# The coefficients' spectrum taken before the last projection instead of after it, in the prologue of a Toeplitz-mixer and slot-MoE kernel

**Profile.** The page is one execution under the profiler, slowest core; times in us unless marked ns, Lnnn a source line. Parts: engine busy times, 40 slices in busy tenths (PEclk is TensorE's granted clock), DMA queues, the critical chain, the costliest instruction groups (busy, mean ns, idle before and its releaser), DMA issues. The chain is left out here.

```text
span 297.0 us, 7161 instructions
## 1 busy us (share of the span) xinstructions
PE 279.4 (94%) x2205; PEld 245.2 (83%) x2205; DVE 234.6 (79%) x601; ACT 162.6 (55%) x391; POOL 172.8 (58%) x234
## 2 busy tenths in 40 slices
PE   8898999999999999999999877999999989999992
PEld 7677999999999999999998766887736768898971
DVE  4769999999999999998998555676476598898851
ACT  2445445556545556455555464767156355766753
POOL 3346788888888889888898420000000345776763
PEclk9999999999999999999999999999999999999998
DMA  6885042344432544333432002552000001323221
GB/s 205 172 269 201 2 148 77 132 159 142 144 94 109 150 144 138 118 100 135 141 133 65 18 20 89 178 192 91 20 0 2 2 0 38 99 83 88 91 88 53
DMA packets 19884, 30.68 MB, mean 103 GB/s; under 512 B 2579, under 2 KB 16278, under 8 KB 19862
## 3 DMA queue, kind: packets, MB, share of 16 engines
q1 hardware_dynamic: 19142, 29.55, 31.7%
q10 hardware_dynamic: 720, 0.85, 0.8%
HBM read 26.19 MB, written 4.20 MB: 102 GB/s over the span
## 5 line engine op out<-in xcount | busy, mean ns | idle before, releaser
L1395 DVE TENSOR_TENSOR shared<-psum,A_i 128x384 f32<-128x384 f32 x64 | 32.6, 550 | 3.5 <-PE psum L591 2.8
L1186 POOL TENSOR_TENSOR shared<-shared 128x768 f32<-128x768 f32 x16 | 29.4, 1838 | 8.7 <-DVE shared L1395 8.7
L1180 POOL TENSOR_TENSOR shared<-shared 128x768 f32<-128x768 f32 x16 | 29.5, 1845 | 5.7 <-DVE shared L1348 5.0
L1395 DVE TENSOR_TENSOR shared<-psum,A_r 128x384 f32<-128x384 f32 x64 | 31.2, 550 | 0.3
L1188 POOL TENSOR_TENSOR shared<-shared 128x768 f32<-128x768 f32 x16 | 29.2, 1822 | 0.2
L656 PE MATMUL psum<-dft_i_sb,shared 128*128 128x128 f32 x192 | 25.4, 282 | 2.0 <-ACT shared L1010 1.3
L645 PE MATMUL psum<-main_sb,shared 128*128 128x128 f32 x192 | 25.8, 279 | 1.1 <-POOL shared L1180 1.1
L656 PEld LDWEIGHTS psum<-dft_i_sb,shared 128*128 128x128 f32 x192 | 22.6, 191 | 3.7 <-issue 2.3
L645 PEld LDWEIGHTS psum<-main_sb,shared 128*128 128x128 f32 x192 | 24.0, 191 | 1.7 <-POOL shared L1180 1.5
L1216 POOL TENSOR_TENSOR shared<-shared,crec 128x512 f32<-128x512 f32 x16 | 16.9, 1058 | 13.9 <-DVE crec L1550 13.8
L1010 ACT ACTIVATE shared<-psum,main_sb 128x256 f32<-128x256 f32 x48 | 19.2, 472 | 10.5 <-PE psum L634 10.5
(11 more groups left out here) (213 smaller groups left out, 816.9 us busy)
## 6 DMA issues: line engine op xcount, KB each, us to landing
exp_sb<-experts SPq DMA_DIRECT2D x16, 768.0 KB, 4.3
x_sb<-x SPq DMA_DIRECT2D x16, 128.0 KB, 2.0
x_scratch<-x_sb SPq DMA_DIRECT2D x16, 128.0 KB, 1.7
tokens_in<-x_scratch SPq DMA_DIRECT2D x16, 128.0 KB, 2.0
x_sb<-x_scratch SPq DMA_DIRECT2D x16, 128.0 KB, 2.1
out<-shared SPq DMA_DIRECT2D x16, 128.0 KB, 1.7
xT_sb<-xT SPq DMA_DIRECT2D x14, 128.0 KB, 2.2
shared<-bias SPq DMA_DIRECT2D x4, 256.0 KB, 2.6
```

What stands on the lines that cost most here:

```text
L1180: tt(g_sb[:, :, :, :].rearrange("p c h n -> p c (h n)"), y_sb[:, :, :, :].rearrange("p c h n -> p c (h n)"), u_sb[:, pb, :, :], ALU.mult). ...
L1186: tt(Y_r[:, :, :], rr[:, :, :], ii[:, :, :], ALU.subtract).then_inc(s_Y, 1)
L1395: last = tt(o[:, q, :], bank[b + q][:, 0:CH], a[:, q, :], ALU.mult)
```

**Starting point.**

| what | value |
|---|---|
| time before, median of 3 (lowest to highest) | 298.49 us (297.54 to 299.88) |
| profiled execution: its own time, its span | 299.08 us, 297.0 us |
| granted TensorE clock, mean | 0.996 |
| PE busy | 279.4 us (94%) |
| PE weight load busy | 245.2 us (83%) |
| DVE busy | 234.6 us (79%) |
| ACT busy | 162.6 us (55%) |
| POOL busy | 172.8 us (58%) |
| DMA | 30.68 MB, mean 103 GB/s |

**Reference program.**

```python
pos_idx = jnp.arange(n)[:, None]                        # n = 256, R = 64, H*DH = 384
h_ = pos_idx @ pos_w + pos_b
for w, bb in ((lw0, lb0), (lw1, lb1), (lw2, lb2)):
    h_ = relu(_srms(h_)) @ w + bb                       # 256 x 64
coefs = relu(_srms(h_)) @ out_w + out_b                 # 256 x 384
a = [coefs[0], coefs[1:] * 0.99**t, coefs[0]]
av, xv = rfft(a, 512), rfft(v, 512)
out = u * irfft(av * xv)[:256]
x = layernorm(x + out @ o_w + o_b)
# dispatch: softmax((q Wq + bq)(x Wk + bk)) over tokens, per head, x Wv
```

**Modification.** Before, the features of the last layer are transposed and multiplied by `out_w` (64 x 384) on TensorE, and VectorE scales the result by the norm and the decay and adds the decayed bias: `coef`. The eight matmuls of 384 columns then contract `coef` over the 256 positions. Now VectorE scales the features themselves (`scaled`, 128 positions x 2 x 65: 64 features, and the decay as column 65). Four matmuls of 256 columns transform them (65 x 256 for each of the real and the imaginary part, in banks 5 and 6), two copies bring the result to SBUF (`spectra`), and four matmuls of 384 columns with a contraction of 65 multiply by `out_w` with `out_b` as its 65th row. The fourth layer's transpose, its copy and its projection are gone, and so are `pbd` and the broadcast load of `out_b` (192 KB). The load of `w_out` (65 x 384) now stands in SP's queue between the write of the row vectors and `dft_t`. ScalarE issues two of its loads later, and casts `vu_hi` later. GpSimd builds the blocks of the query after `vu_lo`. The folded query (`slot_scores`) runs in bank 6 in step 0, between the gate's matmuls and the inverse DFT, after three of the four products; ScalarE copies it out after the gate's activations, and the forward DFT of step 1 waits for that.

```diff
@@ sync: order of the loads
-            sp.dma_start(lin_sb[:, 3 * R:], w_lin[:, 3 * R:]).then_inc(l_lin_out, 16)
...
             sp.dma_start(row_out.rearrange("a (p k) -> p a k", p=P), row_split[:, :, :]).then_inc(st_rows, 16)
+            sp.dma_start(out_w, w_out).then_inc(l_lin_out, 16)
             sp.dma_start(dft_t_sb[:, :, :, :], dft_t).then_inc(l_t, 16)
@@ tensor
-            for layer in range(4):
+            for layer in range(3):
...
-                if layer == 3:
-                    first_v_bias(0)
-                    first_v_bias(1)
-
-            pe.wait_ge(s_dqb, 1)
-            blocks = dq_blocks[:, :, :].rearrange("p h s -> p (h s)")
-            mm(bank[4][:, 0:HS], slot("d_WkT"), blocks, start=True, stop=True)
-            for c in range(2):
-                last = mm(bank[4][:, HS + c:HS + c + 1], blocks[:, c * P:(c + 1) * P], slot("d_bk"),
-                          start=True, stop=True)
-            last.then_inc(s_dA, 1)
-
-            pe.wait_ge(s_coef, 1)
+            first_v_bias(0)
+            first_v_bias(1)
+            warm(WARM_LAYER)
+
+            def slot_scores():
+
+                blocks = dq_blocks[:, :, :].rearrange("p h s -> p (h s)")
+                pe.wait_ge(s_dqb, 1)
+                pe.wait_ge(s_prod, 3)
+                mm(bank[6][:, 0:HS], slot("d_WkT"), blocks, start=True, stop=True)
+                for c in range(2):
+                    last = mm(bank[6][:, HS + c:HS + c + 1], blocks[:, c * P:(c + 1) * P], slot("d_bk"),
+                              start=True, stop=True)
+                last.then_inc(s_dA, 1)
+
             pe.wait_ge(l_t, 16)
-            pe.wait_ge(s_v, 1)
             for part in range(2):
+                for c in range(2):
+                    pe.wait_ge(s_coef, c + 1)
+                    final = mm(bank[5 + part][0:R + 1, 0:NF], scaled[:, c, :], dft_t_sb[:, c, part, :],
+                               start=(c == 0), stop=(c == 1))
+                final.then_inc(s_plin, 1)
+            pe.wait_ge(l_lin_out, 16)
+            for part in range(2):
+                pe.wait_ge(s_spectra[part], 1)
                 for q in range(NQ):
                     if part == 1 and q == 0:
-                        pe.wait_ge(s_prep, 1)
-                    o = bank[A_BANKS[2 * part + q]][:, 0:CH]
-                    mm(o, dft_t_sb[:, 0, part, q * P:(q + 1) * P], coef[:, 0, :], start=True, stop=False)
-                    if part == 0 and q == 0:
-                        pe.wait_ge(s_coef, 2)
-                    mm(o, dft_t_sb[:, 1, part, q * P:(q + 1) * P], coef[:, 1, :], start=False,
+                        pe.wait_ge(s_dqT, 1)
+                    if part == 1 and q == 1:
+                        pe.wait_ge(s_v, 1)
+                    mm(bank[A_BANKS[2 * part + q]][:, 0:CH], spectra[:, part, q * P:(q + 1) * P], out_w, start=True,
                        stop=True).then_inc(s_Aps, 1)
@@ tensor, step
+                    if isinstance(t, int) and t == 1:
+                        pe.wait_ge(s_prep, 1)
                     pe.wait_ge(s_dhi, t + 1)
                     forward(1, 6, vd_hi, vd_lo, s_dlo, t + 1)
...
                     final.then_inc(s_ups, 1)
+                    if isinstance(t, int) and t == 0:
+                        slot_scores()
@@ scalar
             leading_difference(0, 0)
             leading_sum(0, 0)
+            act.wait_ge(s_plin, 8)
+            nc.scalar.activation(spectra[:, 1, :], bank[6][0:R + 1, 0:NF], ACT.Copy).then_inc(s_spectra[1], 1)
             leading(0, 1)
...
+            leading(0, 1)
@@ vector
-                        dve.wait_ge(s_pbd, 2)
-                        stt(coef[:, c, :], bank[5 + c][:, 0:CH], prd[:, c:c + 1], pbd[:, c, :], ALU.mult,
-                            ALU.add).then_inc(s_coef, 1)
+                        ts(scaled[:, c, 0:R], ph[:, c, :], 0.0, prd[:, c:c + 1], ALU.max, ALU.mult).then_inc(s_coef, 1)
 
             difference(0, 0)
             total(0, 0)
+            dve.wait_ge(s_plin, 7)
+            copy(spectra[:, 0, :], bank[5][0:R + 1, 0:NF]).then_inc(s_spectra[0], 1)
+            trailing_difference(0, 0)
             dve.wait_ge(s_dft_hi, 1)
             tt(dft_lo[:, :, :], dft_f_sb, dft_hi[:, :, :], ALU.subtract).then_inc(s_dft_lo, 1)
-            trailing_difference(0, 0)
```

More of the change, by code:

```diff
@@ L70 @@
 W_CONST = {"ident": P, "mean": P, "headmask": HS, "diagmask": 2 * D, "pick": S, "tilemask": HT}
-W_POS = {"pos_w": R, "pos_b": R, "index": 2, "decay": 2, "lin_b": 3 * R, "rows": ROWS // P, "out_b": CH}
+W_POS = {"pos_w": R, "pos_b": R, "index": 2, "decay": 2, "lin_b": 3 * R, "rows": ROWS // P}
 def columns(widths):
@@ L91, in later, with build @@
     return j + (p + k) // 2, (p + k) % 2
-def build(nc, xT, x, w_vu, w_main, w_slot, w_const, w_pos, w_lin, dft_t, dft_f, dft_i, experts, bias_1, bias_g, out):
+def build(nc, xT, x, w_vu, w_main, w_slot, w_const, w_pos, w_lin, w_out, dft_t, dft_f, dft_i, experts, bias_1, bias_g, out):
     ctx = ExitStack()
@@ L220, in build @@
         dft_t_sb = flat_u[:, 0:4 * NF].rearrange("p (a b n) -> p a b n", a=2, b=2)
-        coef = Y_r
+        scaled = Y_r.rearrange("p q c -> p (q c)")[:, 0:2 * (R + 1)].rearrange("p (c r) -> p c r", c=2)
+        spectra = Y_i.rearrange("p q c -> p (q c)")[0:R + 1, 0:2 * NF].rearrange("p (a n) -> p a n", a=2)
         vu_sb = rr.rearrange("p q c -> p (q c)")
@@ L227, in build @@
         pos_sb = vsd_sb[:, 1, :, :].rearrange("p a c -> p (a c)")[:, 0:pos_n]
-        pbd = Y_i
-        lin_sb = y_sb.rearrange("p c h n -> p (c h n)")[0:R, 0:3 * R + CH]
+        lin_sb = y_sb.rearrange("p c h n -> p (c h n)")[0:R, 0:3 * R]
+        out_w = y_sb.rearrange("p c h n -> p (c h n)")[0:R + 1, 3 * R:3 * R + CH]
         x1T_all = sb("x1T_all", [P, B, N])
@@ L238, in build @@
         dqT = sb("dqT", [P, S])
-        dq_blocks = ir.rearrange("p q c -> p (q c)")[:, 0:HS].rearrange("p (h s) -> p h s", h=H)
+        dq_blocks = g_sb.rearrange("p c h n -> p (c h n)")[:, 2 * P:2 * P + HS].rearrange("p (h s) -> p h s", h=H)
         dA = sb("dA", [P, HS])
@@ L327, in build @@
         s_coef, s_Aps, s_A = sem("s_coef"), sem("s_Aps"), sem("s_A")
-        s_zero, st_rows, s_split, s_pbd, s_dqT, s_Aact = sem("s_zero"), sem("st_rows"), sem("s_split"), sem("s_pbd"), sem("s_dqT"), sem("s_Aact")
+        s_zero, st_rows, s_split, s_spectra, s_dqT, s_Aact = sem("s_zero"), sem("st_rows"), sem("s_split"), [sem("s_spectra0"), sem("s_spectra1")], sem("s_dqT"), sem("s_Aact")
         l_lin_out = sem("l_lin_out")
-        l_masks, l_uw, l_out_b, l_query = sem("l_masks"), sem("l_uw"), sem("l_out_b"), sem("l_query")
+        l_masks, l_uw, l_query = sem("l_masks"), sem("l_uw"), sem("l_query")
         l_headmask = sem("l_headmask")
@@ L398, in _ @@
         def _(sp):
-            first_pos = pos_at["out_b"].start
             first_slot = slot_at["d_Wv"].start
-            sp.dma_start(pos_sb[:, 0:first_pos], w_pos[:, 0:first_pos]).then_inc(l_pos, 16)
-            sp.dma_start(lin_sb[:, 0:3 * R], w_lin[:, 0:3 * R]).then_inc(l_lin, 16)
+            sp.dma_start(pos_sb[:, :], w_pos).then_inc(l_pos, 16)
+            sp.dma_start(lin_sb, w_lin).then_inc(l_lin, 16)
             sp.dma_start(const_sb[:, 0:P], w_const[:, 0:P]).then_inc(l_const, 16)
-            sp.dma_start(lin_sb[:, 3 * R:], w_lin[:, 3 * R:]).then_inc(l_lin_out, 16)
             sp.dma_start(dft_f_sb[:, :, :], dft_f).then_inc(l_f, 16)
@@ L540, in _ @@
                     pe.wait_ge(l_lin, 16)
-                if layer == 3:
-                    pe.wait_ge(l_lin_out, 16)
                 warm(WARM_TURN)
                 pe.wait_ge(s_pactT, layer + 1)
-                w = lin_sb[:, layer * R:(layer + 1) * R] if layer < 3 else lin_sb[:, 3 * R:3 * R + CH]
                 for c in range(2):
-                    o = bank[5 + c][:, 0:R] if layer < 3 else bank[5 + c][:, 0:CH]
-                    mm(o, pactT[:, c, :], w, start=True, stop=True).then_inc(s_plin, 1)
+                    mm(bank[5 + c][:, 0:R], pactT[:, c, :], lin_sb[:, layer * R:(layer + 1) * R], start=True,
+                       stop=True).then_inc(s_plin, 1)
                 if layer == 0:
@@ L934, in _ @@
             act.dma_start(vu_sb[:, 0:CH], w_vu[:, 0:CH]).then_inc(l_vw, 16)
-            act.dma_start(pos("out_b"), w_pos[:, pos_at["out_b"]]).then_inc(l_out_b, 16)
-            act.dma_start(vu_sb[:, CH:2 * CH], w_vu[:, CH:2 * CH]).then_inc(l_uw, 16)
-            act.dma_start(xT_sb[:, 1, :], xT[1]).then_inc(l_xT[1], 16)
             leading(0, 0)
@@ L940, in _ @@
             nc.scalar.activation(dft_hi[:, :, :], dft_f_sb, ACT.Copy).then_inc(s_dft_hi, 1)
[L941 to L944, removed]
+            act.dma_start(vu_sb[:, CH:2 * CH], w_vu[:, CH:2 * CH]).then_inc(l_uw, 16)
+            act.dma_start(xT_sb[:, 1, :], xT[1]).then_inc(l_xT[1], 16)
             act.wait_ge(s_dq, 1)
             nc.scalar.activation(dqT[:, :], bank[4][:, 0:S], ACT.Identity, bias=slot("d_bq")).then_inc(s_dqT, 1)
-            act.wait_ge(l_vw, 16)
```

(37 more changed lines are left out.)

**Estimate beforehand.** It took TensorE as the limit before step 0, with the new chain starting behind the row vectors, and later steps unchanged: 298.5 - 0.8 + 0.2 = 297.9 us, between 296.6 and 299.2 us.

**After the run.** Change in run time: -0.56%.

The changed kernel took 297.72 us (median of 20 executions, 295.47 to 303.75) against 299.68 us (median of 20, 297.47 to 306.63) for the kernel before: ratio 0.9944, 95% interval [0.9918, 0.9969], by that ratio 1.7 us less. Medians and ranges are over all executions; ratios leave out the slow ones, over 1.5% above the fastest of their kernel, of which the kernel before had more. With the remaining executions of the two unaltered kernels put together (29 against 66), the means are 297.63 us and 298.58 us, ratio 0.9968 with an interval of [0.9953, 0.9984] by resampling: 0.95 us less. These were not all taken on one chip, so this last figure is the weaker kind. The forecast was 297.9 us, within 1%.

What follows compares the result with a forecast made beforehand.

Steps and rivals of the forecast that it cites:

- The sum of the prediction: Before step 0: transforms 15.3 to 17.0 us, copy until 17.3 us, four matmuls until 19.8 us, against 20.66 us.
- the chain and its prices: TensorE before step 0: four transforms at 0.41 us each, a copy of about 0.4 us, four products at 0.62 us each.
- a wait of 0.3 us for the copy: Transforms end at 17.0 us; the first copy, behind v's difference and sum on VectorE, ends at about 17.3 us.
- the start of the new chain: TensorE waits for row vectors at 14.59 us; with v's bias and warming matmuls, the transform starts at about 15.3 us.
- the query hidden in TensorE's idle time in step 0: Folded query fills the 1.34 us TensorE waits for the gate in step 0, costing TensorE next to nothing.
- VectorE slipping by up to 0.3 us: Step 0: ScalarE's three copies, about 0.7 us, delay v's halves for step 1; VectorE, nearly full, may slip 0.3 us.
- 0.2 us in its sum: The amount added back in the forecast sum, 298.5 - 0.8 + 0.2 = 297.9 us.
- its 0.8 us: Gain before step 0: the four products end at 19.8 us, against 20.66 us for the first forward DFT before.
- the 0.6 us net: Whole kernel: 298.5 us less 0.8 us gained plus 0.2 us given back, forecast 297.9 us.
- an upside of up to 1.5 us: Before step 0: gain of up to 1.5 us if row vectors land sooner, since 192 KB less are loaded.

**Why the prediction was right.**

**The main cause.** Before step 0 TensorE adds the bias to the first v and then makes the spectra; the first forward DFT follows. The change makes TensorE's path from v's bias to that forward DFT shorter, from 6.07 to 5.13 us, when the clock holds. In such an execution the forward DFT started at 19.48 us against 20.66 us before, and everything behind it came that much sooner: the store at 176 us went out 1.1 us sooner. In other executions of the same program TensorE's clock fell to half in this stretch, the path took 6.25 us, and nothing was gained there. What was measured is a mix of both: 0.95 us less over the executions of the two kernels put together (ratio 0.9968). The first comparison had 1.7 us less, with an interval from 0.9 to 2.5 us; that is more than even full clock gives here, and the rest of it isn't explained. The spans bear the first case out: 5 of 32 of the changed kernel lie below 294.9 us, and none of 72 of the kernel before. How many executions fall under the second was not counted, so the mean is not derived from the two cases.

**Which part does it.** With only the folded query moved into step 0, the path from v's bias to the forward DFT took 5.96 us, 0.11 us less than before: TensorE then waits 0.51 us for ScalarE's copy of the first v instead. With only the spectrum's new order it took 5.73 us, 0.34 us less. Both together take 0.94 us off. Row by row, the query's 0.79 us and the eight matmuls' 4.95 us became 0.50 us for nine warming matmuls, 1.94 us for the transforms and 2.36 us for the products with the weights. So the query's place is worth most of the gain, but only with the new order, where TensorE has other work until the first v is copied. Whether the kernel gains by leaving out the nine warming matmuls was not tried.

**The sum of the prediction.** It had the transforms from 15.3 to 17.0 us, the copy ending at 17.3 us and the forward DFT at 19.8 us. An execution at full clock showed the transforms at 15.18 us, the first copy ending at 16.97 us, the products with the weights at 17.12 us, right behind the transforms, and the forward DFT at 19.48 us. So the chain and its prices were right, up to a wait of 0.3 us for the copy that wasn't there.

**A start that was right by luck.** The prediction said that TensorE waits for the row vectors before v's bias at 14.59 us, and so set the start of the new chain by them. In the kernel before, that row has no wait: the row vectors had landed at 13.64 us, and the bias stood behind the removed layer's projection, which held TensorE until then. The projection's 1.5 us could thus have come off until another wait set in. They did not, because in the changed kernel the row vectors landed later, at 14.30 and 14.59 us in its two profiles (against 13.64 and 13.44 us in the two of the kernel before), and TensorE stood idle for 1.87 and 2.54 us until then. The removed projection gave its time to that wait, v's bias stayed where it was, and the start assumed for it held.

**What was given back.** The prediction had the query hidden in TensorE's idle time in step 0, and VectorE slipping by up to 0.3 us behind ScalarE's copies, 0.2 us in its sum. The query left 0.57 us of the 1.34 us gap, and VectorE slipped by 0.1 us and had made it up by 30 us. So next to nothing was given back.

**What it did not see.** It took the clock as given. The layer that was removed had kept TensorE at work while the row vectors were on their way; without it the engine stands idle there. After idle times of 2.54 and 2.36 us the granted clock fell to 0.50 at about 14 us, and the same chain took 6.25 and 6.34 us; after 1.87 and 1.49 us it held. The fall costs 1.1 to 1.2 us, by 6.25 or 6.34 against 5.13 us, which is more than the whole gain. Counted over executions, a mean granted clock of 0.990 or less came in 18 of 56 of the kernels with this idle time, and in 4 of 84 of those without it. With 30 warming matmuls in the gap the profile had the clock at full and the chain at 5.14 us, but 3 of 12 executions still had such a mean and the time didn't fall, so what length of idle time brings the fall, and whether filling it is a cure, stays open. That is the term that was missing. The forecast was near by luck in part: its 0.8 us lies between the 1.2 us gained at full clock and the 0.2 us lost at half clock, and the 0.6 us net is on the low side of the 0.95 us measured.

It also expected the row vectors to land sooner for 192 KB less to load, as an upside of up to 1.5 us. They landed later. The store ahead of them landed in 4.9 to 5.4 us in all five profiles with ScalarE's loads issued as late as in the change, and in 3.9, 4.3 and 4.7 us in the three with them issued as before. With the weights' load put ahead of that store it still took 5.2 us. Whether the two later loads of ScalarE do it was not tried, and stays open.

**What the profiles alone would have said.** The two profiled executions differ by 1.4 us, but their prologues by +0.2 us the wrong way. Their difference is the landing of one store of 128 KB at 176 us, 3.5 us in one and 1.7 us in the other. Over eight profiles that landing took 1.7 to 3.7 us in the five with the new order of the spectrum, and 2.4 to 3.7 us in the three without it, where the executions of the kernel before also show a group of spans near 295.5 us that fits a landing in 1.7 us. It was late when a 16 KB packet of instructions, 1.0 to 1.6 us long, got ahead of the store's last eight packets, which then went only when it had ended. That packet began 1.4 and 0.3 us after the store was issued in two executions of the kernel before, and 5.1 and 1.3 us after it in two of the changed kernel. Eight profiles can't exclude a small bias, but they speak against the change setting it. The Trainium skill, page "DMA: Bandwidth & Descriptors", in its table of latencies ("Latency and other measured facts"), gives HBM access as "0.2 µs avg, 2 µs at high load". The spread here is of that size, but the DMA engines were busy for only 10% of the 5 us around the late store, so this core's traffic as a whole isn't its cause; one packet of instructions in its way is.

**What to carry to other kernels.**

Where a change takes work out of an engine's path, look at what that work had been covering: here it was a wait for a DRAM round trip, and where that wait came to light the clock fell in some executions. A row that starts where a load might have landed isn't a row that waited for it: look for the wait itself. Before you believe a difference of half a per cent between two profiles, match their instructions and find the places where the shift jumps; a jump behind a single DMA landing, at a place the change doesn't touch, belongs to that execution, and the other packets around it can say why. And two moves that are worth 0.11 and 0.34 us alone can be worth 0.94 us together, when one of them alone only hands the path to another wait.

**What the runs showed of the hardware.**

- A store of 128 KB from SBUF to DRAM, with next to no other traffic, landed in 1.7, 2.4, 3.5, 3.6 or 3.7 us after its issue, in one and the same place of near identical programs. It was over 1.7 us where a 16 KB packet of instructions, 0.97 to 1.56 us long, was ahead of its last eight 1 KB packets.
- A store of 3.8 KB to DRAM among large loads took 3.9 to 5.4 us to land.
- TensorE's clock fell to half near the end of idle times of 2.36 and 2.54 us and held through 1.87 us, the last two in two executions of the same program. Nine warming matmuls took 1.17 us at half clock and 0.67 us at full.
- The products with a contraction of 65 took 0.59 us each from the start of the first to the next stage (17.12 to 19.48 us for four), nearly the 0.62 us of those that contract over 128: the shorter contraction made a matmul hardly cheaper here.
